# Value matmuls of attention as four strips of 32 output columns in place of two tiles of 64

**Profile.** How to read it: one execution, slowest core, us unless ns; L and a number is a source line. 1 busy time by engine, 2 the same in 40 slices (tenths; PEclk the granted TensorE clock), 3 DMA queues, 4 the chain that set the end, 5 groups by cost and what they waited for, 6 DMA issues and landing times.

```text
span 1803.8 us, 32772 instructions; the slowest of 8 cores (1792.1 to 1803.8 us)
## 1 busy us (share of the span) xinstructions
PE 1652.2 (92%) x10754; PEld 615.7 (34%) x10754; DVE 889.4 (49%) x1447; ACT 1425.0 (79%) x1457; POOL 166.9 (9%) x205
## 2 busy tenths in 40 slices
PE   1667999999999999999999999886998899999999
PEld 1443233223223323323322332221223444445444
DVE  4563663653454465465355356543567544353353
ACT  4455999999999999999999999996886386585570
POOL 0010000000000000000000010002322202103200
PEclk9878999999999999999999999997999899999999
DMA  9435222221421331222131162168345906519923
GB/s 251 140 87 94 70 56 47 71 60 28 95 59 36 76 73 41 54 71 66 29 83 48 33 118 70 37 171 238 96 121 160 208 36 129 117 47 170 220 67 152
DMA packets 76062, 172.51 MB, mean 96 GB/s; under 512 B 9472, under 2 KB 29312, under 8 KB 74880
## 3 DMA queue, kind: packets, MB, share of 16 engines
q1 hardware_dynamic: 50112, 115.11, 20.3%
q0 software_dynamic: 25792, 55.32, 18.5%
HBM read 146.54 MB, written 33.03 MB: 100 GB/s over the span
## 4 chain that ended last, share of the span: by engine, by line
PE 76%; ACT 6%; DMA 4%; issue 3%; DVE 1%; DVEq 1%; ACTq 1%; SPq 0%
PE ps_m L1010 15%; PE ps_m L1026 13%; PE ps_m L896 9%; PE ps_m L865 9%; PE ps_x L283 9%; PE ps_m L1036 8%; ACT pp L1182 5%; PE ps_x L276 5%; DMA prep<-sT_in 2%; PE ps_x L1076 2%; DMA x2scr<-XT 2%; PE ps_x L1089 2%; PE ps_m L879 1%; PE ps_x L770 1%; PE ps_x L1045 1%
## 5 line engine op out<-in xcount | busy, mean ns | idle before, releaser
L1182 ACT ACTIVATE pp<-ps_m,biasM 128x1024 bf16<-128x1024 f32 x1024 | 1097.0, 1114 | 113.8 <-PE ps_m L1013 89.5
L1010 PE MATMUL ps_m<-qb,kb 64*128 64x512 bf16 x1024 | 395.5, 389 | 39.8 <-ACT pp L1182 35.5
L1013 PE MATMUL ps_m<-qb,kb 64*128 64x512 bf16 x1024 | 397.6, 391 | 0.0
L1026 PE MATMUL ps_m<-pp,vb 128*64 128x512 bf16 x1024 | 321.2, 395 | 5.6 <-DVE oraw L1214 5.5
L1028 PE MATMUL ps_m<-pp,vb 128*64 128x512 bf16 x1024 | 321.3, 396 | 0.0
L1010 PEld LDWEIGHTS ps_m<-qb,kb 64*128 64x128 bf16 x1024 | 94.3, 93 | 335.3 <-issue 334.4
L1036 PE MATMUL ps_m<-pp,mats 128*32 128x512 bf16 x2048 | 206.5, 393 | 0.0
L283 PE MATMUL ps_x<-XT,wqk 128*128 128x512 bf16 x712 | 203.6, 391 | 0.7 <-issue 0.7
L896 PE MATMUL ps_m<-prep,vb 128*128 128x512 bf16 x768 | 173.7, 384 | 0.2
L302 DVE TENSOR_SCALAR raw<-ps_x,cols 128x512 bf16<-128x512 f32 x89 | 66.7, 750 | 187.7 <-PE ps_x L283 187.7
L1501 POOL DMA_DIRECT2D prep<-qwT_in x96 | 51.2, 534 | 1099.7 <-DVE prep L1283 1098.5
(11 more groups left out here) (132 smaller groups left out, 1718.3 us busy)
## 6 DMA issues: line engine op xcount, KB each, us to landing
prep<-sT_in SPq DMA_DIRECT2D x96, 256.0 KB
XT<-rows_in POOLq DMA_DIRECT2D x48, 512.0 KB, 8.8
xt<-x_in SPq DMA_DIRECT2D x32, 512.0 KB, 5.2
swb<-raw SPq DMA_DIRECT2D x192, 64.0 KB, 2.0
prep<-qwT_in POOLq DMA_DIRECT2D x96, 128.0 KB, 4.4
w_bf<-wout SPq DMA_DIRECT2D x48, 256.0 KB, 4.6
XT<-x_in SPq DMA_DIRECT2D x16, 512.0 KB, 13.5
x2scr<-XT SPq DMA_DIRECT2D x16, 512.0 KB, 5.0
```

What stands on the lines that cost most here:

```text
L1010: t.matmul(ps_s[:, o0:o0 + 512], kb[0:64, k0:k0 + 128], qb_[0:64, q0:q0 + 512], start=True, stop=True, tile_position=(0, 0))
L1013: t.matmul(ps_s[:, o0 + 512:o0 + 1024], kb[64:128, k0:k0 + 128], qb_[64:128, q0:q0 + 512], start=True, stop=True, tile_position=(64, 0)).t ...
L1026: t.matmul(ps_o[0:64, :], vb[:, v0:v0 + 64], pp[:, b0:b0 + 512], start=(kt == 0), stop=(kt == 31), tile_position=(0, 0))
L1182: s.activation(pp[:, (j % NPB) * 1024:(j % NPB) * 1024 + 1024], ps_s[:, (j % 2) * 1024:(j % 2) * 1024 + 1024], AF.Exp, bias=biasM[:, p % 2 ...
```

**Old kernel.**

| | before |
|---|---|
| time, median of 3 runs | 1808.1 us (1806.57 to 1808.25) |
| span of the profiled execution, slowest core | 1803.8 us |
| spans of the 8 cores | 1792.1 to 1803.8 us |
| granted TensorE clock, core 3 (the slowest) | 0.974 |
| TensorE matmuls busy (PE) | 1652.2 us (92%), 10754 matmuls |
| TensorE weight loads busy (PEld) | 615.7 us (34%), 10754 loads |
| ScalarE busy (ACT) | 1425.0 us (79%) |
| VectorE busy (DVE) | 889.4 us (49%) |
| GpSimd busy (POOL) | 166.9 us (9%) |

**Task.**

```python
# x: (4, 4096, 1024) f32, 16 heads of 64
def attn(x, ...):
    q, k, v = ...                       # projections, RoPE on q and k
    scores = jnp.einsum('bhsd,bhed->bhse', q, k) * scale
    attn = jax.nn.softmax(scores, axis=-1)
    out = jnp.einsum('bhse,bhed->bhsd', attn, v)
    return out.transpose(0, 2, 1, 3).reshape(b, l, e) @ Wo.T + bo

x = x + attn(_layernorm(x), ...)
x = x + ffn(_layernorm(x), ...)         # 3 blocks of two quantized LoRA linears
```

**Patch.** For each key tile the two value matmuls, each 64 output columns wide (one head), become four, each 32 output columns wide. Strips 0 and 1 stream the first head's exponentials, strips 2 and 3 the second head's. Each strip writes its own 32 partitions of `ps_o`; the same values come out at the same places. Nothing else is touched.

```diff
-                        t.matmul(ps_o[0:64, :], vb[:, v0:v0 + 64], pp[:, b0:b0 + 512],
-                                 start=(kt == 0), stop=(kt == 31), tile_position=(0, 0))
-                        t.matmul(ps_o[64:128, :], vb[:, v0 + 64:v0 + 128],
-                                 pp[:, b0 + 512:b0 + 1024],
-                                 start=(kt == 0), stop=(kt == 31), tile_position=(0, 64))
+                        for i in range(4):
+                            h0 = b0 + (i // 2) * 512
+                            t.matmul(ps_o[32 * i:32 * i + 32, :],
+                                     vb[:, v0 + 32 * i:v0 + 32 * i + 32], pp[:, h0:h0 + 512],
+                                     start=(kt == 0), stop=(kt == 31), tile_position=(0, 32 * i))
```

**Outcome.** The edit saved 2.7% of the run time.

| | before | after |
|---|---|---|
| time, median | 1807.9 us (4 runs) | 1758.1 us (4 runs) |
| ratio to before, 95% interval | | 0.9727 (0.9710 to 0.9744) |
| span of the profiled execution, slowest core | 1803.8 us | 1756.4 us |
| spans of the 8 cores | 1792.1 to 1803.8 us | 1746.8 to 1756.4 us |
| granted TensorE clock, the slowest core of each | 0.974 | 0.975 |

The kernel is 49.8 us faster. The granted clock is the same, so the time doesn't come from there. Some executions show a lower granted clock on one half of the chip's cores and take longer; the medians and ratios given here leave them out.

The account below looks back on a forecast made before the run. The prediction took TensorE to set attention's pace, ScalarE close behind. Shape changes saved 41 to 56 us, 37 to 50 on the chain, 40 after waits: 1808 - 40 = 1768 us, range 1742 to 1815 in 8 of 10 cases.

Parts of the forecast that it names:

- one change of the array's shape: Between value and ones matmuls in attention: 0.32 us should become 0.21 to 0.24, once for two key tiles.
- The added instructions: In attention: 2048 more matmuls and as many weight loads, taken as hidden under running matmuls.
- The slower outcome that it named: Value quads in attention take 0.33 us each, three 0.99 instead of 0.89; about 1855 us; slower given 0.18.
- The size of one round: In attention, two key tiles: 0.08 to 0.11 us less, 512 times, 41 to 56 us.
- The 0.21 us: Low end of the 0.21 to 0.24 us forecast from value matmuls to ones matmuls once they share a shape.
- nine tenths of the attention chain: Share of attention's chain that is not ScalarE's; it leaves 37 to 50 us of the saving.
- new waits for exponentials: In attention some of the 37 to 50 us comes back, as ScalarE has little slack; 40 us taken.
- The stage after attention: The part of the kernel behind attention: forecast to give nothing.

**Why the prediction was right.**

**The direction and the mechanism.** The prediction said that the change takes away one change of the array's shape (64 rows for scores, 64 columns for values, 32 columns for ones) for every two key tiles, and that this, and not the strips themselves, pays. That is the main cause of the measured 49.8 us, and runs show it. With strips in the second value product of every two only, so that the shape changes as often as before, the time stayed the same (ratio 1.0002, 0.9989 to 1.0015). With strips in the first of the two only, so that it changes once more, the kernel was slower by 46 us (ratio 1.0253, 1.0209 to 1.0298). Both have the same number of matmuls and weight loads and the same half of the strips. Neighbouring groups of the same shape start 0.22 to 0.24 us apart, groups of different shapes 0.31 to 0.34 us apart (medians of all rounds), whether 32 columns follow 64, 64 follow 32, or the values follow the scores. The Trainium skill says, in "TensorEngine Tiling (Array Packing)" under "Key Properties", that a change of the tiling mode drains the engine while a change of tile within a mode doesn't. The traces agree in that the groups stand further apart across a change, and in that the ones' weight loads started together with their matmuls before, and 0.21 us ahead of them, under the value matmuls, once both had the same shape. Whether the 0.1 us is the draining or the load of 0.093 us that is no longer hidden, no run here separates.

**The added instructions.** The prediction took 2048 more matmuls and as many loads as free, because four strips with their loads already fitted into one group. They were free: all eight loads of the value quads ended within 0.12 us, under the first quad, and a value quad took 0.226 us to the next where a pair of 64 took 0.240. The slower outcome that it named, quads that stream no faster than 0.33 us when they stand back to back, didn't come: three quads in a row, values, values, ones, take 0.764 us with the change of shape at their end, not 0.99.

**The size of one round.** This is the term that was mis-sized. The prediction read 0.08 to 0.11 us for the change of shape that goes away from one round; over all rounds a round got 0.121 us shorter. The gap between values and ones fell by 0.097 us, within that range; the other 0.024 us are two small ones that the prediction didn't count, 0.014 us between the two value products and 0.010 us from the ones to the next matmul. Over 512 rounds that is 62 us and not 41 to 56. The 0.21 us that it took as the shortest distance within one shape stands in none of the rows that it shows, where that distance is 0.24; measured between value products and ones it is 0.216.

**What reaches the time.** The prediction put nine tenths of the attention chain on other engines than ScalarE, took something off for new waits for exponentials, and came to 40 us. That is 40 of 48.5 us, the middle of its 41 to 56, or 0.82. Measured, 50 of 62 us arrived, 0.80. So the 10 us by which it forecast too little come from the size of the round. The share came out so near partly by luck. The new waits for exponentials are real: over the eight head pairs TensorE waited 8.2 us more for them, 0.5 to 0.7 us in each of the first six pairs, 3.0 in the seventh and 1.6 in the last (means of the 8 cores), out of 13 us that the pairs fell short of 0.121 us for each round. But the prediction gave one reason, ScalarE, and the traces show a second: in the last head pair, which gave 2.8 of a possible 7.7 us, 38 us of the chain are transfers of scales, in both kernels alike, and its first 48 steps took 69.2 us with rounds of 0.764 us, 68.5 with 0.885 and 68.4 with 0.999. That the transfers set these steps is read from the chain. Why the first pair gave 5.9 us and not 7.1, as the three behind it, stays open: its waits for exponentials grew by 0.6 us only. The nine tenths themselves are no measure: although the exponentials carried 7.8% of the chain from 100 to 1290 us, 93 us, leaving half of each out made the kernel before only 38 us faster. A share of the chain isn't what its owner's removal gives. The stage after attention gave nothing, as forecast (427.0 us before, 428.6 after).

**What to carry to other kernels.**

Write down the sequence of array shapes that TensorE goes through in the inner loop, and read the distance from start to start between neighbouring groups: here 0.22 to 0.24 us within a shape and 0.31 to 0.34 us across, for 512 columns. Where neighbours can have the same shape, even if one of them is cut finer than it needs and has twice the instructions, each change of shape that goes away is worth about 0.1 us times its count, as far as TensorE sets the pace: of 62 us here 50 arrived, and steps that waited for transfers gave nothing. Only a cut that joins two groups helps: half of the strips gave nothing where they moved the change of shape, and cost 46 us where they added one.

**What the runs showed of the hardware.**

Cutting a 64-column stationary operand into two of 32, with both halves streaming the same moving data at once, cost nothing in the stream: 2048 matmuls and 2048 loads more, and the distance between two groups was 0.226 us where it had been 0.240. The granted clock of the slowest core was 0.974 before and 0.975 after. The weight loads of the ones matmuls started 0.214 us ahead of them, under running matmuls, where the group ahead had the same shape, and 0.002 us ahead of them where it had another. A change of shape cost about 0.1 us from 64 columns to 32 and from 32 to 64 alike; from the scores, of 64 rows, to the values it was 0.320 us in both kernels, where groups of one shape stood 0.22 to 0.24 us apart.
